# Layernorm statistics and residual of the attention output tiles: statistics in pieces beside the last batch, inverse deviation on ScalarE, residual as one VectorE operation

## The edit

In the last batch's attention the bias product and the tile's matmuls take 4 steps instead of 8. The `newton` chain on VectorE goes there: VectorE makes the statistics in two pieces in neighbouring steps (`u_first`, `u_mean`, and `l2_first`, `l2_mean` for the second layernorm), and ScalarE makes the inverse deviation by a logarithm and an exponential (`u_rs`, `l2_rs`). The normalization and residual, before a 128x1024 ScalarE pass out of PSUM (`al`) and a GpSimd addition (`residual`), become a ScalarE pass that adds the negative scaled mean to the input rows in SBUF (`shift_x`) and one VectorE operation `PT[3] * urs + xmt` (`u_add`), there and in the scan. In the scan both `newton` chains stay; PT[3] is given back by `u_add` instead of `al`.

```diff
     unm = [at(f"unm{i}", 2, F32) for i in range(2)]
     lrs = [at(f"lrs{i}", 2, F32) for i in range(2)]
     lnmr = [at(f"lnmr{i}", 2, F32) for i in range(2)]
+    negm = [at(f"negm{i}", 1, F32) for i in range(4)]
 
     wq = at("wq_sb", 8192, BF16, o_kf)
     qs = [at(f"qs{i}", 4096, BF16, o_kf + 16384 + 8192 * i) for i in range(2)]
@@ -220,7 +221,9 @@
         s_xm = [sem(f"s_xm{i}") for i in range(2)]
         s_u = sem("s_u")
         s_urs = sem("s_urs")
-        s_al = sem("s_al")
+        s_um = sem("s_um")
+        s_lm = sem("s_lm")
+        s_xsh = sem("s_xsh")
         s_x1 = sem("s_x1")
         s_lrs = sem("s_lrs")
         s_l2a = sem("s_l2a")
@@ -510,11 +513,6 @@
                     gp.wait_ge(s_nst, 16 * a)
                 gp.tensor_mul(nrm[0:64, :], avs[0:64, :], rbt[0:64, :]).then_inc(s_nrm, 1)
 
-            def residual(w):
-                gp.wait_ge(s_xm[w % 2], 16 * (w // 2 + 1))
-                gp.wait_ge(s_al, w + 1)
-                gp.tensor_add(x1t[w % 2], x1t[w % 2], xmt[w % 2]).then_inc(s_x1, 1)
-
             def apply_l2(w):
                 gp.wait_ge(s_lrs, w + 1)
                 if w >= 2:
@@ -548,9 +546,7 @@
                     gp.dma_start(out=bo_row[0:1, :], in_=bo_d).then_inc(s_brow, 16)
                 if A >= U0:
                     w, r = divmod(A - U0, UGAP)
-                    if r == 10:
-                        residual(w)
-                    if w >= 1 and r == 2:
+                    if w >= 1 and r == 0:
                         if w == 1:
                             gp.wait_ge(s_tr[0], 16 * (NZ // 4))
                             gp.wait_ge(s_tr[1], 16 * (NZ // 4))
@@ -559,8 +555,6 @@
             for t in range(NT):
                 for m in range(8):
                     w = UPRE + 2 * t + (m >= 5)
-                    if m in (1, 5) and w < NU:
-                        residual(w)
                     if m in (2, 6) and w < NU:
                         apply_l2(w)
             for f in range(NU):
@@ -622,11 +616,45 @@
                 chained()
                 ve.tensor_single_scalar(m_out, h, -1.0, ALU.mult).then_inc(done, 1)
 
+            def u_first(w):
+                ve.wait_ge(s_u, w + 1)
+                chain(ve.bn_stats(ubn[0][:, 0:6], PT[3][:, 0:512]))
+
+            def u_mean(w):
+                chain(ve.bn_stats(ubn[0][:, 6:12], PT[3][:, 512:1024]))
+                chained()
+                chain(ve.bn_aggr(umv[0][:, 0:2], ubn[0]))
+                chained()
+                ve.tensor_single_scalar(negm[0], umv[0][:, 0:1], -1.0,
+                                        ALU.mult).then_inc(s_um, 1)
+
+            def u_add(w):
+                p = w % 2
+                ve.wait_ge(s_xsh, w + 1)
+                if w >= 2:
+                    ve.wait_ge(s_x1st[p], 16 * (w // 2))
+                    ve.wait_ge(s_l2a, w - 1)
+                else:
+                    ve.wait_ge(s_ap, NZ)
+                ve.scalar_tensor_tensor(x1t[p], PT[3], urs[p][:, 0:1], xmt[p],
+                                        ALU.mult, ALU.add).then_inc(s_x1, 1)
+
+            def l2_first(w):
+                ve.wait_ge(s_x1, w + 1)
+                chain(ve.bn_stats(ubn[1][:, 0:6], x1t[w % 2][:, 0:512]))
+
+            def l2_mean(w):
+                chain(ve.bn_stats(ubn[1][:, 6:12], x1t[w % 2][:, 512:1024]))
+                chained()
+                chain(ve.bn_aggr(umv[1][:, 0:2], ubn[1]))
+                chained()
+                ve.tensor_single_scalar(negm[1], umv[1][:, 0:1], -1.0,
+                                        ALU.mult).then_inc(s_lm, 1)
+
             def u_stats(w):
                 p = w % 2
                 ve.wait_ge(s_u, w + 1)
-                if w >= 2:
-                    ve.wait_ge(s_al, w - 1)
+                ve.wait_ge(s_xsh, w)
                 full_stats(PT[3], ubn[0], umv[0][:, 0:2])
                 newton(umv[0][:, 0:1], umv[0][:, 1:2], 0, 1, urs[p][:, 0:1],
                        unm[p][:, 0:1], s_urs)
@@ -678,10 +706,16 @@
                                      ALU.min).then_inc(s_msk, 1)
                 if A >= U0:
                     w, r = divmod(A - U0, UGAP)
-                    if r == 8 and w < UPRE:
-                        u_stats(w)
-                    if r == 1 and w >= 1:
-                        l2_stats(w - 1)
+                    if w < UPRE and r == 4:
+                        u_first(w)
+                    if w < UPRE and r == 5:
+                        u_mean(w)
+                    if w < UPRE and r == 8:
+                        u_add(w)
+                    if w < UPRE and r == 9:
+                        l2_first(w)
+                    if w < UPRE and r == 10:
+                        l2_mean(w)
             ve.wait_ge(s_av, KVS)
             for mc in range(8):
                 zero = sub3(mtab, 0, [0, 4], [1, 64])
@@ -695,6 +729,8 @@
                     w = UPRE + 2 * t + (m >= 5)
                     if m in (1, 5) and w < NU:
                         u_stats(w)
+                    if m in (2, 6) and w < NU:
+                        u_add(w)
                     f, i, g = gates[n % 2]
                     t1, t2 = tt[2 * (n % 2):2 * (n % 2) + 2]
                     cs = slice(256 * m, 256 * (m + 1))
@@ -752,16 +788,35 @@
                 sc.wait_ge(s_row, 2 * a + 2)
                 sc.dma_start(out=rd[a:a + 1, :], in_=rbt[64:65, :]).then_inc(s_rst, 16)
 
-            def al(w):
+            def small_chain(inst):
+                nact[0] += 1
+                inst.then_inc(s_act, 1)
+                sc.wait_ge(s_act, nact[0])
+
+            def u_rs(w):
                 p = w % 2
+                sc.wait_ge(s_um, w + 1)
+                small_chain(sc.activation(urs[p][:, 0:1], umv[0][:, 1:2], AF.Ln, bias=eps[:, 0:1]))
+                small_chain(sc.activation(urs[p][:, 0:1], urs[p][:, 0:1], AF.Exp, scale=-0.5))
+                sc.activation(unm[p][:, 0:1], negm[0], AF.Identity,
+                              scale=urs[p][:, 0:1]).then_inc(s_urs, 1)
+
+            def l2_rs(w):
+                p = w % 2
+                sc.wait_ge(s_lm, w + 1)
+                if w >= 2:
+                    sc.wait_ge(s_l2a, w - 1)
+                small_chain(sc.activation(lrs[p][:, 0:1], umv[1][:, 1:2], AF.Ln, bias=eps[:, 0:1]))
+                small_chain(sc.activation(lrs[p][:, 0:1], lrs[p][:, 0:1], AF.Exp, scale=-0.5))
+                sc.activation(lnmr[p][:, 0:1], negm[1], AF.Identity,
+                              scale=lrs[p][:, 0:1]).then_inc(s_lrs, 1)
+
+            def shift_x(w):
+                p = w % 2
+                sc.wait_ge(s_xm[p], 16 * (w // 2 + 1))
                 sc.wait_ge(s_urs, w + 1)
-                if w >= 2:
-                    sc.wait_ge(s_x1st[p], 16 * (w // 2))
-                    sc.wait_ge(s_l2a, w - 1)
-                else:
-                    sc.wait_ge(s_ap, NZ)
-                sc.activation(x1t[p], PT[3], AF.Identity, bias=unm[p][:, 0:1],
-                              scale=urs[p][:, 0:1]).then_inc(s_al, 1)
+                sc.activation(xmt[p], xmt[p], AF.Identity,
+                              bias=unm[p][:, 0:1]).then_inc(s_xsh, 1)
 
             sc.wait_ge(s_setup, 1)
             for z in range(6):
@@ -798,8 +853,12 @@
                     rstd(z)
                 if A >= U0:
                     w, r = divmod(A - U0, UGAP)
-                    if r == 9 and w < UPRE:
-                        al(w)
+                    if w < UPRE and r == 6:
+                        u_rs(w)
+                    if w < UPRE and r == 7:
+                        shift_x(w)
+                    if w < UPRE and r == 11:
+                        l2_rs(w)
             evac_av(63)
             row_ln(63)
             row_exp(63)
@@ -918,7 +977,7 @@
                         te.wait_ge(s_vev, KVS)
                         te.wait_ge(s_kev, KVS // 2)
                     else:
-                        te.wait_ge(s_al, w)
+                        te.wait_ge(s_x1, w)
                 for dc in range(dc0, dc1):
                     for j in range(2):
                         te.matmul(PT[3][:, 512 * j:512 * (j + 1)],
@@ -1000,8 +1059,8 @@
                     v_tile(G)
                 if A >= U0:
                     w, r = divmod(A - U0, UGAP)
-                    if r < 8 and w < UPRE:
-                        u_part(w, r, r + 1)
+                    if r < 4 and w < UPRE:
+                        u_part(w, 2 * r, 2 * r + 2)
             for A in range(KVS - LAG, KVS):
                 av(A)
             gate_x(0)
@@ -1044,7 +1103,7 @@
             wo_tile(1)
             te.wait_ge(s_wl["uo"], 32)
             te.wait_ge(s_cb, 8 * NT)
-            te.wait_ge(s_al, NU)
+            te.wait_ge(s_x1, NU)
             for st in range(2):
                 for mc in range(8):
                     for h in range(2):
```

## The computation

```python
x = x + layernorm(attn(layernorm(x)))          # x is 16 x 2048 x 1024, 16 heads of 64, causal, w_u and b_u at the end
x = x + layernorm(ffn(layernorm(x)))
# attn: softmax(q k^T / 8, causal) v, then @ w_u + b_u
# ffn, with the batch axis (16) as the time axis of a scan, c0 = in_c:
#   f = sigmoid(xt @ wf.T + c @ uf.T + bf); i = sigmoid(...wi, ui, bi); g = tanh(...wc, uc, bc)
#   c = f * c + i * g
#   h = tanh(x @ wo.T + c_final @ uo.T + bo)
# layernorm(x) = (x - mean(x)) / sqrt(var(x) + 1e-5), no scale or shift
```

## The kernel as it stood

| what | value |
|---|---|
| median time | 3673.55 us (3655.86 to 3974.35) |
| profiled execution | 3650.87 us, span of its slowest core 3649.3 us |
| spans of all cores | 3635.6 to 3649.3 us |
| PE (TensorE matmul) busy | 3395.5 us, 93% |
| DVE (VectorE) busy | 2122.4 us, 58% |
| ACT (ScalarE) busy | 1268.1 us, 35% |
| POOL (GpSimd) busy | 708.7 us, 19% |
| share of the chain that ended last | PE 82%, DVE 7%, issue 3%, DMA 3%, SPq 3% |

### Profiler output for the unedited kernel

The page is one execution under the profiler, slowest core; times in us unless marked ns, Lnnn a source line. Parts: engine busy times, 40 slices in busy tenths (PEclk is TensorE's granted clock), DMA queues, the critical chain, the costliest instruction groups (busy, mean ns, idle before and its releaser), DMA issues.

```text
span 3649.3 us, 78394 instructions; the slowest of 8 cores (3635.6 to 3649.3 us)
## 1 busy us (share of the span) xinstructions
PE 3395.5 (93%) x26276; PEld 2402.4 (66%) x26276; DVE 2122.4 (58%) x5561; ACT 1268.1 (35%) x2340; POOL 708.7 (19%) x517
## 2 busy tenths in 40 slices
PE   3679999999999999999999999997589999999996
PEld 1235777777777777777777777775367777777842
DVE  2435666666666666666666666644445555555267
ACT  1310434444343434343443434333422222222244
POOL 3311122121212121221212121100211111111034
PEclk8889999999999999999999999999799999999998
DMA  9975666656565666655554545322523222321257
GB/s 202 266 201 139 141 146 142 153 136 150 134 150 139 152 140 146 143 144 139 128 132 122 132 125 133 95 95 85 150 82 92 80 70 85 93 80 59 70 196 254
DMA packets 492117, 485.53 MB, mean 133 GB/s; under 512 B 353552, under 2 KB 402704, under 8 KB 488272
## 3 DMA queue, kind: packets, MB, share of 16 engines
q1 hardware_dynamic: 484944, 455.21, 46.7%
q0 software_dynamic: 6656, 25.17, 4.8%
q10 hardware_dynamic: 128, 0.13, 0.0%
HBM read 362.85 MB, written 81.92 MB: 122 GB/s over the span
## 4 chain that ended last, share of the span: by engine, by line
PE 82%; DVE 7%; issue 3%; DMA 3%; SPq 3%; ACT 1%; POOL 1%; DVEq 0%; POOLq 0%; ACTq 0%
PE PB L906 25%; PE PB L894 25%; PE PB L872 7%; PE PA L857 6%; PE PA L965 5%; PE PA L949 5%; PE PB L924 3%; PE PB L965 3%; PE PB L949 2%; SPq L276 2%; PE PA L983 1%; DVE ubn L597 1%; DVE ubn L598 1%; DMA lnm<-lnb 1%; DMA xs<-xg 1%
## 5 line engine op out<-in xcount | busy, mean ns | idle before, releaser
L787 ACT ACTIVATE ex<-PA 128x1024 bf16<-128x1024 f32 (+15 forms) x1024 | 638.1, 624 | 1284.3 <-PE PA L857 1274.3
L906 PE MATMUL PB<-wb,lnf 128*128 128x256 bf16 x8192 | 1061.9, 273 | 8.6 <-DVE va L656 8.5
L894 PE MATMUL PB<-lnf,wb 128*128 128x512 bf16 x4096 | 1050.8, 379 | 7.9 <-issue 3.6
L906 PEld LDWEIGHTS PB<-wb,lnf 128*128 128x128 bf16 x8192 | 763.2, 98 | 100.8 <-issue 18.6
L656 DVE CAST va<-PB 128x256 bf16<-128x256 f32 x1024 | 435.1, 425 | 497.5 <-PE PB L906 493.4
L503 POOL TENSOR_SCALAR lnb<-xs,nm,rs 128x1024 bf16<-128x1024 f32 x288 | 345.9, 1201 | 1865.1 <-ACT rs L734 1759.0
L894 PEld LDWEIGHTS PB<-lnf,wb 128*128 128x128 bf16 x4096 | 374.9, 97 | 345.2 <-issue 32.5
L872 PEld LDWEIGHTS PB<-ex,va 128*65 128x65 bf16 x4096 | 357.5, 113 | 273.2 <-issue 58.2
L677 DVE TENSOR_TENSOR ex<-ex,mtab 128x64 bf16<-128x64 bf16 x1024 | 387.9, 380 | 187.5 <-ACT ex L787 186.4
L872 PE MATMUL PB<-ex,va 128*65 128x256 bf16 (+15 forms) x4096 | 425.1, 225 | 48.4 <-DVE ex L677 46.0
L670 DVE CAST kf<-PB 128x512 bf16<-128x512 f32 x512 | 352.7, 689 | 191.3 <-PE PB L894 183.4
(11 more groups left out here) (110 smaller groups left out, 3164.9 us busy)
## 6 DMA issues: line engine op xcount, KB each, us to landing
xs<-xg SPq DMA_DIRECT2D x256, 512.0 KB, 4.8
xs<-xm SPq DMA_DIRECT2D x64, 512.0 KB, 5.0
wb<-wkb SPq DMA_DIRECT2D x64, 512.0 KB, 4.3
wb<-wvb SPq DMA_DIRECT2D x64, 512.0 KB, 5.4
x1d<-xs SPq DMA_DIRECT2D x32, 512.0 KB, 2.6
l<-ln SPq DMA_DIRECT2D x32, 512.0 KB, 4.2
x1r<-x1d SPq DMA_DIRECT2D x32, 512.0 KB, 6.3
y<-x1r SPq DMA_DIRECT2D x32, 512.0 KB, 4.1
```

The lines of the kernel that those rows point to most:

```text
L787: sc.activation(sub3(ex[A % NEX], vs, [256, 4], [1, 256 - vs]), sub3(PT[A % 2], vs, [256, 4], [1, 256 - vs]), AF.Exp, scale=1.0 / 64.0).th ...
L894: mm = te.matmul(KP, wb[u % 2][:, 256 * dmc + 128 * hl:256 * dmc + 128 * (hl + 1)], lnf[b % 2][:, 2048 * dmc + 512 * g4:2048 * dmc + 512 * ...
L906: mm = te.matmul(VP, lnf[b % 2][:, 2048 * dmc + 128 * i:2048 * dmc + 128 * (i + 1)], wb[u % 2][:, 2048 + 256 * dmc:2048 + 256 * (dmc + 1)] ...
```

## Timing with the edit

Run time went down by 1.3%.

The changed kernel takes 3616.14 us, median of 4 runs (3615.71 to 3622.99). Against the kernel before on the same chips the ratio is 0.9872, 95% interval [0.9827, 0.9917]: faster by 1.3%, some 47 us of 3663 (3616.14 / 0.9872). In some executions of the kernel before and of the experiments one die or both run slower at a lower clock; the ratios leave those out, so they aren't those of the medians, and where a profiled execution was such a one only cores 0 to 3, which were not slowed, are read.

The account below looks back on a forecast made before the run. It took order, with no engine full, to bound the last batch's attention, and TensorE's wait for new state the scan. Terms -29 (attention), -5 (its end), +6 (scan) make -28 us from about 3656: 3628 us, range 3600 to 3662.

Parts of the forecast that it names:

- the scan's term: Scan: chains stay, VectorE gets the 1.4 us pass against less GpSimd disturbance; 0.4 us for each of 14 steps, about 6 lost.
- the main cause: Last batch's attention: order bounds it; dependent small operations, roughly 3.5 us of each 5.3 between masks, leave VectorE; about 29 us gained.
- Pieces: Last batch's attention: VectorE's remaining statistics go in pieces of 0.7 to 1.4 us between masks, mostly hidden by steps in flight.
- The period per tile: Last batch's attention: the period of 12 steps falls from 23.8 to 18 us, over 5 periods about 29 us gained.
- ScalarE's small operations: Last batch's attention: ScalarE gets six small operations with their waits, about 2 us a tile.
- the load of the gate weights `ui`: End of the attention: statistics ending earlier let the 10.7 us load start with the last scores, about 5 us more gained.
- the 1.4 us pass: VectorE's added pass of 1024 elements from PSUM, about 1.4 us; in the scan it counts against less GpSimd disturbance.
- some relief from GpSimd: Scan: less disturbance by GpSimd offsets part of the 1.4 us pass, leaving 0.4 us lost in each of 14 steps.
- The way to the other side: ScalarE's waits hold up exponentials, attention gains only 10 us; pass costs the scan 20 us: 3675 us; slower given 0.03.

## Review

### Why the prediction was nearly right in sum and wrong in the scan

The forecast was 3628 us (3600 to 3662), a gain of 28 us from an assumed 3656: 34 us gained in the last batch's attention and its end, 6 us lost in the scan. Measured were 3616.14 us, a ratio of 0.9872 [0.9827, 0.9917], some 47 us. The cores' mean span fell by 41.6 us: the attention by 31.5, the scan by 8.6. The direction and the main cause were right; the scan's term had the wrong sign, an error of 15 us. Of the 19 us by which the gain exceeds the forecast the scan is 15 and the reference some 7 (3656 against the 3663 that the ratio implies), less 2.5 for the attention.

**Main cause: the `newton` chains no longer stand between the masks.** The claim was that the attention is bound by order, not by a full engine. The stage fell from 147.8 to 116.3 us. On the profiled cores it fell by 33.5 us and TensorE's waits for masks by 33.9, from 46.0 to 12.1. Moving only the inverse deviation from VectorE to ScalarE in the kernel before brought the stage to 126.7 us; putting only the chain back into the changed kernel brought it to 135.1. Either way the chain is 19 to 21 of the 31.5 us. The other 10 to 13 belong to the new steps, the product in 4 steps and the one-operation residual together; they were not told apart.

**Pieces: argued for, not needed.** The forecast split what stays of the statistics into pieces of 0.7 to 1.4 us between masks, small enough for the steps in flight to hide. With each statistics made whole in one step the attention took 115.1 us, no more than with pieces. A block of some 2 us is hidden by the steps in flight as well as one of 1.3.

**Sizes in the attention.** The period per tile was put at 18 us, from 23.8, and measured 18.8 on the profiled core, from 24.3 as a mean of the same block. The residual operation was put at 1.4 us and takes 1.28. ScalarE's small operations were put at 2 us a tile; they take 0.29, 0.20 and 0.29 us, twice per tile, and ScalarE waited another 13.6 us in all for the statistics, which the sum had as a risk only; before, its normalizing pass waited 26.8 us for them. At the end, the load of the gate weights `ui` was to start with the last scores, 5 us earlier. It didn't: it still waits for GpSimd's last application, and from the last second statistics to the first recurrent matmul it is 17.3 us (2622.93 to 2640.19) where it was 20.0. So 2.7 us gained, not 5.

**The step that failed: the 1.4 us pass delays the scan's state.** In the scan the forecast added VectorE's residual operation, 1.4 us, to the chain that TensorE waits for, took off some relief from GpSimd, for whose size it gave no row, and put the 0.4 us left in each of 14 steps down as 6 us lost. Measured were 8.6 us gained. Two things were missed: VectorE had a hole at that place, and GpSimd's addition stretched the operation behind the hole. VectorE's timeline of the kernel before, and GpSimd's:

```profile
2708.80 0.43 DVE L709 TENSOR_TENSOR cc<-tt,tt 128x256 f32<-128x256 f32 x1
2710.59 1.20 DVE L704 TENSOR_TENSOR tt<-gt,cc 128x256 f32<-128x256 f32 x1 [1.36 <-ACT gt L817]
```

```profile
2709.15 2.35 POOL L516 TENSOR_TENSOR xs<-xs,xs 128x1024 f32<-128x1024 f32 x1 [14.25 <-ACT xs L763]
```

and VectorE's of the changed kernel:

```profile
2682.45 0.42 DVE L745 TENSOR_TENSOR cc<-tt,tt 128x256 f32<-128x256 f32 x1
2682.79 1.28 DVE L639 SCALAR_TENSOR_TENSOR xs<-PB,urs,xs 128x1024 f32<-128x1024 f32 x1
2684.15 0.43 DVE L740 TENSOR_TENSOR tt<-gt,cc 128x256 f32<-128x256 f32 x1
```

Before, VectorE waited 1.36 us for ScalarE's gate, and the gate multiplication then took 1.20 us, ending at 2711.79, just behind GpSimd's addition (2711.50). After, the residual operation fills that hole: counted from the statistics at the step's start (2702.57 before, 2676.14 after) the multiplication starts 8.0 us later in both. But it takes 0.43 us, as there is no GpSimd addition beside it. So the state comes earlier, and TensorE's wait for it falls from 1.79 to 1.94 us a step to 1.20 to 1.56; in 13 steps, from 24.1 to 16.7 us. With a GpSimd addition of 1.89 us put back beside it, used by nothing, the multiplication took 0.77 us and the scan 797.0 to 800.3 us on four cores, against 792.9 to 794.6 on the same cores: some 5 of the 8.6 us are lost again. That the rest is due to the longer addition of before (2.35 us) is argued, not shown. The changed scan behind the old attention took 794.8 us, so this gain doesn't come from the new attention.

The same contention stays at another place. GpSimd's application of the second layernorm runs beside VectorE's last write of the state (`cb`) ahead of each of the 13 waits, in both kernels, and this write takes 1.15 us (once 1.23). Of the 128 such writes of the scan all that have the operation beside them are that long (27 before, 26 after), and all others take 0.42 or 0.43. GpSimd's timeline of the changed kernel, then VectorE's:

```profile
2845.82 1.53 POOL L520 TENSOR_SCALAR lnb<-xs,lrs,lnmr 128x1024 bf16<-128x1024 f32 x1 [23.51 <-DVE lnmr L617]
```

```profile
2846.47 1.15 DVE L744 TENSOR_TENSOR cb<-tt,tt 128x256 bf16<-128x256 f32 x1
2847.54 0.41 DVE L745 TENSOR_TENSOR cc<-tt,tt 128x256 f32<-128x256 f32 x1
```

By an estimate from these numbers another 0.7 us a step, some 9 us, stands there; moving this operation was not tried.

The Trainium skill, "SBUF — State Buffer", section "Who interferes with whom", says that a VectorE instruction with two SBUF inputs contends with a GpSimd instruction that reads SBUF. This case's traces agree: the two-input multiplication ended 0.3 us behind GpSimd's addition (1.20 us instead of 0.43), while the residual operation, one of whose two tiles comes from PSUM, took 1.28 us with and without a GpSimd addition running.

**The way to the other side**, in which the pass delays the state by its full 1.4 us and ScalarE's waits leave the attention a gain of 10 us, did not come: the pass doesn't delay the state, and although ScalarE waits for statistics, the attention gains three times the 10 us. Its 3675 us was no sum of its terms either: 10 us gained and 20 lost from 3656 make 3666.

### What to carry to other kernels

Where no engine is full, look for the longest run of dependent small operations that one engine puts between two pieces of work another engine waits for, and move the dependent part to an engine with room; splitting what is left was worth nothing here. Before an added operation is charged to a chain, read from the timeline whether the engine is idle at that place and what else gets shorter when an operation of another engine goes. An addition moved off GpSimd can give time back on VectorE by the two-input operations that ran beside it.

### What was not expected of the hardware

The gain of the whole, 1.28%, is more than that of its halves: 0.31% with the new attention alone and 0.16%, not clear of noise, with the new scan alone. With the new attention and the old scan the scan took 821.8 us, not 802.5. There TensorE waited 2.21 to 2.50 us in 12 of 13 time steps, each time with a gap of 0.46 or 0.47 us in one of VectorE's chains ahead of it, and behind nine of the 13 waits the granted clock fell to 0.50 (1.2 GHz) for about 3 us; over the scan's middle it read 0.97. In the kernel before, the waits were 1.79 to 1.94 us and it read 1.00 on the profiled core. With only the inverse deviation moved, six of the 13 waits were 2.19 or 2.20 us, the clock fell six times, and the scan took 813.8 us. So the old scan stood close to a loss that a few tenths of a us bring out, and the changed scan, at 1.20 to 1.56 us, stands farther from it: behind the new attention it is worth 821.8 - 793.9 = 27.9 us, against 8.6 beside the kernel before. What makes the gaps, in code that didn't change, stays open.
